# Four graph layers in one kernel: the last layer's marked-row sum moved behind the node loop, its layer-norm squares moved to ScalarE

## The chip, the cores and the metric

The kernel runs on one core of a Trainium2 chip. The metric is the device time of one execution in microseconds (us): 4953.48 in the median of 3 runs (4947.84 to 4955.80). The profile was taken from one execution of 4956.63 us; its instructions span 4954.9 us. The engines are named as the profile names them: PE is TensorE, DVE is VectorE, ACT is ScalarE, POOL is GpSimd, SP is SyncE.

## The reference, cut to what matters

```python
def _layernorm(x, axis=-1, eps=1e-05):
    m = jnp.mean(x, axis=axis, keepdims=True)
    v = jnp.var(x, axis=axis, keepdims=True)
    return (x - m) / jnp.sqrt(v + eps)
...
    h = jnp.maximum(_layernorm(x, axis=-1), 0.0)
    x = x + _L0_gnn_ref(h, edge_weight, edge_index)
    h = jnp.maximum(_layernorm(x, axis=-1), 0.0)
    x = x + _L1_gnn_ref(h, edge_index, L1_gnn_w, L1_gnn_fc_w, L1_gnn_fc_b, L1_gnn_bias)
    h = jnp.maximum(_layernorm(x, axis=-1), 0.0)
    x = x + _L2_gnn_ref(h, edge_index, edge_attr_16, L2_gnn_W1, L2_gnn_b1, L2_gnn_W2, L2_gnn_b2)
    h = jnp.maximum(_layernorm(x, axis=-1), 0.0)
    x = x + _L3_gnn_ref(h, src, dst)
    return x
```

`x` has 100,000 nodes of 32 features, and there are 50,000 edges, sorted by `dst`. Only the last layer, `_L3_gnn_ref`, is touched here. It scales each node's row by one over the root of its out-degree, gathers the rows of `src`, sums them by `dst`, and scales the sums by one over the root of the in-degree:

```python
        out_deg = jnp.clip(jax.ops.segment_sum(ones, src, num_segments=n), 1.0)
        in_deg = jnp.clip(jax.ops.segment_sum(ones, dst, num_segments=n), 1.0)
        x = node_f * jax.lax.rsqrt(out_deg)[:, None]
        agg = jax.ops.segment_sum(x[src], dst, num_segments=n)
        return agg * jax.lax.rsqrt(in_deg)[:, None]
```

## The kernel before, in words

**Tiling.** The edges lie on 128 partitions, 392 on each, and are worked on in 28 chunks of 14 edges per partition (`C = 14`, `CHUNKS = 28`). The nodes lie on the same partitions, 784 on each, and are worked on in 28 chunks of 28 (`NC = 28`). Every engine runs its own program; there is no scheduler. The order on each engine is the order of the code, and the engines meet at semaphores: `take(engine, s)` waits for `s` to reach 1 and lowers it again. On DVE `link` makes each instruction wait for the one before it.

**The last layer.** It begins on POOL with a gather and a scatter of one row, then with 28 times 14 gathers (`gather2`, L459, each gather issued at L384), one for each column of 14 edges, into `got2[0]` and `got2[1]` in turn. POOL may fill a buffer again when DVE has added to `got_used`, which it does at L1834, after it has read the chunk's rows and made the variance. So POOL is at most two chunks ahead.

DVE runs a loop of 14 turns, two chunks in each (`for b in range(2)`). For each chunk it calls two functions one after the other:

- `l3_rows`: waits for the 14 gathers, normalizes the 14 rows (`center`, `root`, `scaled`), scans them over the edges so that sums by `dst` come out (L1840), scales (L1842), adds the residual rows `X3` (L1843), and writes `R8`. Then it multiplies the new part of `R8` by the mark `markD` (L1845), sums the product over the chunk's 14 rows (L1846) and adds that to `fix` (L1847). `markD` is 1 at the last edge of a partition's first segment if that segment reaches back into the partition before; that row's sum is only known when all partitions have been chained.
- `default_rows`: normalizes 28 rows of nodes that no edge reaches, from `node_in` into `node_out`; ACT then stores them.

`center` (L1022) is a sum over 32 features (L1024), a subtraction of the mean (L1025), a square (L1027), a sum (L1028) and the variance (L1029), all on DVE. DVE then adds to `var_ready`; ACT takes the square root (`root`, L667) and adds to `std_ready`; DVE takes the reciprocal (L1035). Beside the roots ACT makes a spread copy of the segment factors for each chunk (`spread`, L711) and issues the store of the node rows (L779). SP loads the node rows ahead.

**After the loop.** DVE waits for the last two stores of node rows and adds to `nodes_done` (L1868). Only then does POOL scatter the 392 columns of `R8` into the output (L387), because these rows overwrite the default ones, and then the one row per partition in `fix`, for which it waits for `fix_ready` to reach 5. DVE meanwhile chains the partitions (`carries`) and finishes `fix` (L1870, L1871).

Of the kernel before, what the change touches and what calls it, by code (L numbers as in the profile page):

```python
# [6 lines left out]
ALU = mybir.AluOpType  # L7
ACT = mybir.ActivationFunctionType
AX = mybir.AxisListType
# [7 lines left out]
F = 32  # L17
# [3 lines left out]
C = 14  # L21
T = 392
CHUNKS = T // C
# [4 lines left out]
NC = ROWS // CHUNKS  # L28
# [20 lines left out]
def build_gnn(nc, x, src, dst, attr, ew, w, fc_w, fc_b, bias, W1, b1, W2, b2, out):  # L49
# [12 lines left out]
    with ExitStack() as ctx:  # L62
# [3 lines left out]
        def sem(name):  # L66
            return ctx.enter_context(nc.semaphore(name))
# [26 lines left out]
        code7, deg_src, markD = (kept[:, q * T:(q + 1) * T] for q in range(1, 4))  # L94
# [12 lines left out]
        fix = sb("fix", [P, RW])  # L107
        fix_c = sb("fix_c", [P, RW])
# [108 lines left out]
        R8 = over(xs_flat, 0, [P, T, F])  # L217
# [10 lines left out]
        with ExitStack() as late:  # L228
# [3 lines left out]
            cen, sqr = (lb(n, [P, NC, F]) for n in ("cen", "sqr"))  # L232
# [11 lines left out]
        sameD, wholeD, lastD, digitD = moreS, base4, lastS, digit4  # L244
# [9 lines left out]
        facx = [then(xs_flat, [P, F, C1]) for _ in range(2)]  # L254
# [7 lines left out]
        best = then(xs_flat, [P, C, F])  # L262
# [4 lines left out]
        def bank(name):  # L267
# [27 lines left out]
        pass_written, pass_loaded, pay_made = sem("pass_written"), sem("pass_loaded"), sem("pay_made")  # L295
        ends_ready, ends_turned, carry_ready, carry_turned = (
            sem("ends_ready"), sem("ends_turned"), sem("carry_ready"), sem("carry_turned"))
        var_ready, std_ready = sem("var_ready"), sem("std_ready")

        hist_hot, hist_free, totals_ready, offset_ready = rank_hot, rank_free, spread_ready, hist_ready  # L300
# [40 lines left out]
        def take(eng, s, n=1):  # L341

            eng.wait_ge(s, n)
            eng.sem_inc(s, -n)  # L344
# [295 lines left out]
        def _(act):  # L640
# [19 lines left out]
            for q in range(2):  # L660
                act.wait_ge(x_half_in, 16 * (q + 1))
                nc.scalar.activation(XS[:, q * T:(q + 1) * T, 0:F], x_half[:, :, :], ACT.Copy).then_inc(x_half_used, 1)

            def root(n, m=1):
                for _ in range(m):
                    take(act, var_ready)
                    nc.scalar.activation(std[:, 0:n], var[:, 0:n], ACT.Sqrt).then_inc(std_ready, 1)  # L667
# [41 lines left out]
            def spread(dest, b, row, c):  # L709
                take(act, fac_used[b])  # L710
                nc.scalar.activation(dest[:, :, 1:C1], row[:, bass.ts(c, C)].unsqueeze(1).to_broadcast([P, F, C]),  # L711
                                     ACT.Copy).then_inc(fac_ready[b], 1)
# [36 lines left out]
            with act.Fori(0, TURNS) as i:  # L749
                for b in range(2):  # L750
                    c = i * 2 + b
# [20 lines left out]
            with act.Fori(0, TURNS) as i:  # L772
                for b in range(2):
                    c = i * 2 + b
                    root(C)
                    spread(facx[b], b, sameD, c)
                    root(NC)
                    take(act, node_ready[b])
                    act.dma_start(ov[:, bass.ts(c, NC), :], node_out[b][:, :, :]).then_inc(node_stored[b], 16)  # L779
# [212 lines left out]
        def _(dve):  # L992
# [3 lines left out]
            def link(ins):  # L996

                chain[0] += 1
                ins.then_inc(dve_chain, 1)
                dve.wait_ge(dve_chain, chain[0])  # L1000

            def chain_end():
                if chain[0]:
                    dve.sem_inc(dve_chain, -chain[0])
                chain[0] = 0
# [6 lines left out]
            def per_row(a, n, f=F):  # L1012

                return a.unsqueeze(2).to_broadcast([P, n, f])
# [3 lines left out]

            ln = [cenA, sqrA]

            def center(src_ap, n):

                cen, sqr = ln
                link(v.tensor_reduce(sums[:, 0:n], src_ap, AX.X, ALU.add))  # L1024
                link(v.scalar_tensor_tensor(out=cen[:, 0:n, :], in0=per_row(sums[:, 0:n], n), scalar=-1.0 / F,  # L1025
                                            in1=src_ap, op0=ALU.mult, op1=ALU.add))
                link(v.tensor_tensor(sqr[:, 0:n, :], cen[:, 0:n, :], cen[:, 0:n, :], ALU.mult))  # L1027
                link(v.tensor_reduce(var[:, 0:n], sqr[:, 0:n, :], AX.X, ALU.add))  # L1028
                link(v.tensor_scalar(var[:, 0:n], var[:, 0:n], 1.0 / F, 1e-5, ALU.mult, ALU.add))  # L1029
                dve.sem_inc(var_ready, 1)  # L1030
# [42 lines left out]
            def carries(op, values, factors, f, back=None):  # L1073

                neutral = 0.0 if op == ALU.add else -BIG
                link(v.tensor_copy(ends[:, 0, 0:f], values))
                v.tensor_copy(ends[:, 1, 0:f], factors.to_broadcast([P, f])).then_inc(dve_chain, 1)
                chain[0] += 1
                if back:
                    link(v.tensor_copy(ends[:, 0, f:2 * f], back[0]))  # L1080
                    v.tensor_copy(ends[:, 1, f:2 * f], back[1].to_broadcast([P, f])).then_inc(dve_chain, 1)
                    chain[0] += 1
                dve.wait_ge(dve_chain, chain[0])
                dve.sem_inc(ends_ready, 1)
                v.memset(carryT[:, :], neutral).then_inc(dve_chain, 1)
                v.memset(carryT_back[:, :], neutral).then_inc(dve_chain, 1)
                chain[0] += 2
                take(dve, ends_turned)
                link(v.tensor_copy(endsT[:, :, :], carry_ps[0:F, 0:2 * P].rearrange("f (a p) -> f a p", a=2)))
                if op == ALU.max:  # L1090
                    link(v.tensor_scalar(endsT[:, 1, :], endsT[:, 1, :], -1.0, BIG, ALU.add, ALU.mult))
                op0 = ALU.mult if op == ALU.add else ALU.add
                ins = v.tensor_tensor_scan(carryT[:, 1:P + 1], endsT[:, 1, :], endsT[:, 0, :], neutral, op0, op)
                if back:

                    ins.then_inc(dve_chain, 1)
                    chain[0] += 1
                    ins = v.tensor_tensor_scan(carryT_back[:, P - 2::-1], endsT[:, 1, P - 1:0:-1],
                                               endsT[:, 0, P - 1:0:-1], neutral, op0, op)
                link(ins)  # L1100
                dve.sem_inc(carry_ready, 1)
                take(dve, carry_turned)
                if back:
                    v.tensor_copy(carry_back[:, :], carry_ps[:, 256 + F:256 + 2 * F]).then_inc(dve_chain, 1)
                    chain[0] += 1
                link(v.tensor_copy(carry[:, :], carry_ps[:, 256:256 + F]))
# [722 lines left out]
            def l3_rows(b, c, i):  # L1829

                cols = bass.ts(c, C)
                landed(got_in[b], i * FULL + FULL * (3 * TURNS + 1))
                center(got2[b][:, :, :], C)
                dve.sem_inc(got_used[b], 1)  # L1834
                root(C)
                link(v.tensor_tensor(std[:, 0:C], std[:, 0:C], deg_src[:, cols], ALU.mult))
                link(v.tensor_copy(fin[b][:, :, 0], segx[1 - b][:, :, C]))
                scaled(columns_of(fin[b]), C)
                take(dve, fac_ready[b])
                link(v.tensor_tensor_scan(flat2(segx[b]), flat2(facx[b]), flat2(fin[b]), 0.0, ALU.mult, ALU.add))  # L1840
                dve.sem_inc(fac_used[b], 1)
                link(v.tensor_tensor(best, columns_of(segx[b]), per_row(rs_in[:, cols], C), ALU.mult))  # L1842
                link(v.tensor_tensor(R8[:, cols, :], best, X3[:, cols, :], ALU.add))  # L1843
                dve.sem_inc(row8_ready, 1)
                link(v.tensor_tensor(best, R8[:, cols, :], per_row(markD[:, cols], C), ALU.mult))  # L1845
                link(v.tensor_reduce(fix_c[:, 0:F], best.rearrange("p c w -> p w c"), AX.X, ALU.add))  # L1846
                link(v.tensor_tensor(fix[:, 0:F], fix[:, 0:F], fix_c[:, 0:F], ALU.add))  # L1847

            def default_rows(b):

                take(dve, node_loaded[b], 16)
                take(dve, node_stored[b], 16)
                link(v.tensor_tensor(node_out[b][:, :, :], node_in[b][:, :, :], per_feature(bias_sb[:, :], NC), ALU.add))
                dve.sem_inc(node_used[b], 1)
                center(node_out[b][:, :, :], NC)
                root(NC)
                scaled(sqr[:, :, :], NC)
                link(v.tensor_tensor(node_out[b][:, :, :], node_out[b][:, :, :], sqr[:, :, :], ALU.add))
                dve.sem_inc(node_ready[b], 1)
# [7 lines left out]
                take(dve, node_stored[b], 16)  # L1867
            dve.sem_inc(nodes_done, 1)  # L1868
            carries(ALU.add, segx[1][:, :, C], wholeD[:, T - 1:T], F)
            link(v.tensor_tensor(fix[:, 0:F], fix[:, 0:F], gain[:, :], ALU.add))  # L1870
            link(v.scalar_tensor_tensor(out=fix[:, 0:F], in0=carry[:, :], scalar=fix_std[:, 0:1], in1=fix[:, 0:F],  # L1871
                                        op0=ALU.mult, op1=ALU.add))
# [33 lines left out]
```

## Time and profile before

| | |
|---|---|
| median of 3 runs | 4953.48 us |
| the profiled execution | 4956.63 us, span 4954.9 us |
| DVE busy over the span | 2966.5 us (60%) |
| POOL busy over the span | 3276.4 us (66%) |
| ACT busy over the span | 766.2 us (15%) |
| the chain that ended last, as the page has it | POOL 8%; issue 3%; DVEq 0% |
| last layer, first gather of a chunk | 3850.39 us |
| last layer, DVE's loop | 3869.21 to 4437.2 us |
| final scatter | from 4440.42 us to the end |

The page divides the span into 40 slices of about 124 us. The last layer's loop takes slices 31 to 35 and part of the 36th, the final scatter the last four. A chain that is followed back from the last instruction stops at the first scatter, since that one waited for a semaphore that DVE's own queue raised; for what lies before it the waits of the engines have to be read by themselves.

### The profile page before, as it was taken

The page shows a single profiled execution, that of the slowest core. Times are in us where ns is not written, and L with a number is a line of the kernel's source. Part 1 is how long each engine was busy: PE and PEld are TensorE (multiplying, and loading weights), DVE is VectorE, ACT ScalarE, POOL GpSimd, SP SyncE. Part 2 cuts the span into 40 slices and gives each one's busy share as a digit, 9 for nine tenths or more (in the row PEclk, how much of TensorE's full clock was granted, in tenths as well). Part 3 has the DMA queues.
Part 4 walks back from the last instruction along what each step waited for, and adds up shares of the span by engine and source line. Part 5 has one row for each costly group of instructions (what it writes and reads, how often), then busy time and mean ns, then how long its engine had stood idle before and what let it go on. Part 6 is the DMA issues. An engine that isn't in the chain of part 4 may idle for free. (4 is left out here: it accounts for less than half of the span.)

```text
span 4954.9 us, 41861 instructions
## 1 busy us (share of the span) xinstructions
PE 1536.9 (31%) x10560; PEld 1164.4 (24%) x10560; DVE 2966.5 (60%) x7494; ACT 766.2 (15%) x1449; POOL 3276.4 (66%) x3172
## 2 busy tenths in 40 slices
PE   7735413555655530000005455145555000000000
PEld 2112103554545530000005444033444000000000
DVE  8857746888888869993463242266555688860000
ACT  1001112332333310000001111033333000000000
POOL 0067776777777763887736777776563777747777
PEclk9867756787887765555555555565555555555555
DMA  6121141111111121011100000111111122210000
GB/s 241 66 73 27 27 141 40 39 43 39 43 41 39 43 82 63 11 12 13 13 6 23 23 25 23 31 46 45 45 44 32 51 60 56 56 41 13 13 13 12
DMA packets 151641, 216.98 MB, mean 44 GB/s; under 512 B 56970, under 2 KB 129554, under 8 KB 149394
## 3 DMA queue, kind: packets, MB, share of 16 engines
q1 hardware_dynamic: 46770, 147.28, 8.6%
q0 software_dynamic: 100672, 54.93, 7.3%
q10 hardware_dynamic: 4032, 12.85, 0.7%
q8 instruction: 68, 1.11, 0.1%
q14 instruction: 99, 0.81, 0.1%
HBM read 119.83 MB, written 111.05 MB: 47 GB/s over the span
## 5 line engine op out<-in xcount | busy, mean ns | idle before, releaser
L384 POOL DMA_INDIRECT XS<-x_table,idx_i x784 | 883.7, 1127 | 355.4 <-issue 236.0
L384 POOL DMA_INDIRECT got<-x_table,dst_i x392 | 385.0, 982 | 379.6 <-DMA x_table<-XS 248.2
L387 POOL DMA_INDIRECT x_table<-put,row_i x392 | 407.3, 1039 | 221.9 <-issue 123.3
L384 POOL DMA_INDIRECT XS<-x2s_table,kept x392 | 404.1, 1031 | 219.1 <-issue 116.0
L387 POOL DMA_INDIRECT out_dram<-XS,kept x392 | 379.6, 968 | 168.8 <-issue 127.2
L384 POOL DMA_INDIRECT got<-aug_table,src_i x392 | 396.6, 1012 | 134.8 <-issue 119.2
L387 POOL DMA_INDIRECT pay_table<-put,XS x392 | 404.8, 1033 | 119.5 <-issue 119.5
L790 PE MATMUL carry_ps<-ident,ends 128*32 128x128 f32 x8 | 3.0, 372 | 1437.2 <-PEq L344 1437.2
L863 PE MATMUL J_ps<-hot_lo,hot_hi 128*128 128x392 f16 x1584 | 362.3, 367 | 247.8 <-DVE hot_lo L1282 247.8
L790 PEld LDWEIGHTS carry_ps<-ident,ends 128*32 128x32 f32 x8 | 0.8, 101 | 1438.1 <-issue 1438.1
L895 PE MATMUL J_ps<-XS 128*128 128x196 f16 x1584 | 185.0, 281 | 435.8 <-PEq L344 435.4
L667 ACT ACTIVATE std<-var 128x14 f32<-128x14 f32 (+1 forms) x169 | 37.2, 220 | 1632.8 <-ACTq L344 1632.7
L895 PEld LDWEIGHTS J_ps<-XS 128*128 128x128 f16 x1584 | 156.2, 110 | 452.2 <-issue 446.9
L1282 DVE TENSOR_SCALAR hot_lo<-iota_row,lo_c 128x392 f16<-128x392 f16 x792 | 255.5, 323 | 0.0
L1024 DVE TENSOR_REDUCE sums<-XS 128x28 f32<-128x896 f32 (+1 forms) x113 | 108.7, 962 | 219.9 <-DMA XS<-x_table,idx_i 194.5
L863 PEld LDWEIGHTS J_ps<-hot_lo,hot_hi 128*128 128x128 f16 x1584 | 121.1, 106 | 489.5 <-DVE hot_lo L1282 453.6
L1281 DVE TENSOR_SCALAR hot_hi<-iota_row,hi_c 128x256 f16<-128x256 f16 x792 | 229.2, 289 | 9.4
L1672 DVE TENSOR_TENSOR put<-HD,XS 128x448 f32<-128x448 f32 x28 | 25.5, 910 | 304.4 <-DVEq L344 304.4
L1423 DVE SCALAR_TENSOR_TENSOR XS<-XS 128x128 f32<-128x128 f32 (+3 forms) x396 | 195.1, 544 | 0.0
L904 PE MATMUL past_ps<-XS 128*128 128x196 f16 x1584 | 186.0, 265 | 0.0
L934 PE MATMUL past_ps<-ident,HD 128*128 128x128 f32 x392 | 103.7, 428 | 217.2 <-PEq L344 217.2
L965 PE MATMUL past_ps<-ident,XS 128*81 128x128 f32 x224 | 55.1, 427 | 366.6 <-PEq L344 366.6
(375 smaller groups left out, 4946.6 us busy)
## 6 DMA issues: line engine op xcount, KB each, us to landing
XS<-key_rows SPq DMA_DIRECT2D x99, 256.0 KB
x_table<-XS SPq DMA_DIRECT2D x1, 14112.0 KB, 34.9
aug_table<-XS SPq DMA_DIRECT2D x1, 14112.0 KB, 38.2
HD<-in_x_dram SPq DMA_DIRECT2D x2, 6272.0 KB, 21.9
x_table<-in_x_dram SPq DMA_DIRECT2D x1, 12544.0 KB, 53.5
XS<-x_table,idx_i POOLq DMA_INDIRECT x784, 2.4
XS<-x_table SPq DMA_DIRECT2D x28, 448.0 KB, 3.4
out_dram<-XS ACTq DMA_DIRECT2D x28, 448.0 KB, 2.6
```

The source lines that it names most:

```text
L384: return pool.indirect_dma_start(dest, None, table, bass.IndirectOffsetOnAxis(ap=rows, axis=0))
L387: return pool.indirect_dma_start(table, bass.IndirectOffsetOnAxis(ap=rows, axis=0), data, None)
L667: nc.scalar.activation(std[:, 0:n], var[:, 0:n], ACT.Sqrt).then_inc(std_ready, 1)
L863: t = nc.tensor.matmul(J_ps[q][:, 0:LO2], hot_hi[g % 4][:, q * P:(q + 1) * P], hot_lo[g % 4][:, :], start=False, stop=True, skip_group_che ...
L895: t = nc.tensor.matmul(J_ps[q // 2][:, (q % 2) * LO:(q % 2 + 1) * LO], A_hi[(k % 2) * 4 + j][:, q * P:(q + 1) * P], A_lo[(k % 2) * 4 + j], ...
L904: t = nc.tensor.matmul(past[j], hotT[j][:, q * P:(q + 1) * P], table[:, q * LO:(q + 1) * LO], start=(n == 0), stop=(n == 7), skip_group_ch ...
L934: t = nc.tensor.transpose(past_ps[g % 2][:, (j - j0) * P:(j - j0 + 1) * P], prod[:, j, :, :].rearrange("p h f -> p (h f)"), ident[:, :])
L965: t = nc.tensor.transpose(turn_banks[g][0:CAT, (j - j0) * P:(j - j0 + 1) * P], cat[:, j, :], ident[:, :])
L1024: link(v.tensor_reduce(sums[:, 0:n], src_ap, AX.X, ALU.add))
L1281: v.tensor_scalar(hot_hi[g % 4][:, :], iota_row[:, 0:2 * P], hi_c[:, j:j + 1], None, ALU.is_equal)
L1282: v.tensor_scalar(hot_lo[g % 4][:, :], iota_row[:, 0:LO2], lo_c[:, j:j + 1], None, ALU.is_equal).then_inc(hist_hot, 1)
L1423: ins = v.scalar_tensor_tensor(out=junkA[j], in0=keyrow[k % 2][:, 0:n], scalar=key_c[:, t:t + 1], in1=mask4[:, 4 * P - n:4 * P], op0=ALU.i ...
```

## The change

There are two edits, both in the last layer. First, the three DVE instructions on `markD` leave `l3_rows` and stand in a loop of their own over the 28 chunks, behind `nodes_done` and `carries`, that is beside POOL's final scatter. Second, `center` gets an argument: in the last layer DVE does not square the centered rows but adds to `cen_ready`; ACT squares them (`square`) and adds to `sqr_ready`. The spread copy on ACT now stands between the square and the root of the 14 rows.

```diff
+            def square(n):
+                take(act, cen_ready)
+                nc.scalar.activation(sqr[:, 0:n, :], cen[:, 0:n, :], ACT.Square).then_inc(sqr_ready, 1)
+
...
                     c = i * 2 + b
+                    square(C)
+                    spread(facx[b], b, sameD, c)
                     root(C)
-                    spread(facx[b], b, sameD, c)
+                    square(NC)
                     root(NC)
...
-                link(v.tensor_tensor(sqr[:, 0:n, :], cen[:, 0:n, :], cen[:, 0:n, :], ALU.mult))
+                if squares_on_act:
+                    dve.sem_inc(cen_ready, 1)
+                    take(dve, sqr_ready)
+                else:
+                    link(v.tensor_tensor(sqr[:, 0:n, :], cen[:, 0:n, :], cen[:, 0:n, :], ALU.mult))
...
                 dve.sem_inc(row8_ready, 1)
-                link(v.tensor_tensor(best, R8[:, cols, :], per_row(markD[:, cols], C), ALU.mult))
-                link(v.tensor_reduce(fix_c[:, 0:F], best.rearrange("p c w -> p w c"), AX.X, ALU.add))
-                link(v.tensor_tensor(fix[:, 0:F], fix[:, 0:F], fix_c[:, 0:F], ALU.add))
...
             dve.sem_inc(nodes_done, 1)
             carries(ALU.add, segx[1][:, :, C], wholeD[:, T - 1:T], F)
+            chain_end()
+            with dve.Fori(0, CHUNKS) as c:
+                cols = bass.ts(c, C)
+                link(v.tensor_tensor(best, R8[:, cols, :], per_row(markD[:, cols], C), ALU.mult))
+                link(v.tensor_reduce(fix_c[:, 0:F], best.rearrange("p c w -> p w c"), AX.X, ALU.add))
+                link(v.tensor_tensor(fix[:, 0:F], fix[:, 0:F], fix_c[:, 0:F], ALU.add))
+                chain_end()
             link(v.tensor_tensor(fix[:, 0:F], fix[:, 0:F], gain[:, :], ALU.add))
```

On DVE, in the loop of the last layer, the end of one chunk's `l3_rows` and the start of `default_rows` (L1853) stand so before:

```order
L1840 SCALAR_TENSOR_TENSOR XS<-XS 128x480 [waits dve_chain,fac_ready0]
L1842 ISA [waits dve_chain]
L1842 TENSOR_TENSOR XS<-XS,tailS 128x448
L1843 ISA [waits dve_chain]
L1843 TENSOR_TENSOR XS<-XS,HD 128x448
L1845 ISA [waits dve_chain]
L1845 TENSOR_TENSOR XS<-XS,kept 128x448
L1846 TENSOR_REDUCE fix_c<-XS 128x32 [waits dve_chain]
L1847 TENSOR_TENSOR fix<-fix,fix_c 128x32 [waits dve_chain]
L1853 TENSOR_TENSOR XS<-XS,bias_sb 128x896 [waits dve_chain,node_loaded0,node_stored0]
L1024 TENSOR_REDUCE sums<-XS 128x28 [waits dve_chain]
L1025 SCALAR_TENSOR_TENSOR cen<-sums,XS 128x896 [waits dve_chain]
```

The same place in the changed kernel, whose lines are numbered some ten higher (L1853, L1854 and L1861 were L1842, L1843 and L1853), up to the variance of the node rows:

```order
L1851 SCALAR_TENSOR_TENSOR XS<-XS 128x480 [waits dve_chain,fac_ready0]
L1853 ISA [waits dve_chain]
L1853 TENSOR_TENSOR XS<-XS,tailS 128x448
L1854 ISA [waits dve_chain]
L1854 TENSOR_TENSOR XS<-XS,HD 128x448
L1861 TENSOR_TENSOR XS<-XS,bias_sb 128x896 [waits dve_chain,node_loaded0,node_stored0]
L1031 TENSOR_REDUCE sums<-XS 128x28 [waits dve_chain]
L1032 SCALAR_TENSOR_TENSOR cen<-sums,XS 128x896 [waits dve_chain]
L1039 TENSOR_REDUCE var<-sqr 128x28 [waits dve_chain,sqr_ready]
L1040 TENSOR_SCALAR var<-var 128x28 [waits dve_chain]
```

The three instructions on the marks and the square are gone from here, and the sum of the squares waits for ACT. Behind the loop and behind `carries`, whose last row is the first one here, DVE now has:

```order
L1117 COPY carry<-carry_ps 128x32 [waits dve_chain,carry_turned]
L1879 UNCONDITIONAL_BRANCH [waits dve_chain]
L1879 ISA
L1881 ISA
L1881 TENSOR_TENSOR XS<-XS,kept 128x448
L1882 TENSOR_REDUCE fix_c<-XS 128x32 [waits dve_chain]
L1883 TENSOR_TENSOR fix<-fix,fix_c 128x32 [waits dve_chain]
L1879 REGISTER_ALU [waits dve_chain]
L1879 COMPARE_AND_BRANCH
L1885 TENSOR_TENSOR fix<-fix,gain 128x32
```

These are the same three instructions, run 28 times. On ACT one chunk of the last layer's loop stands so before:

```order
L667 ACTIVATE std<-var 128x14 [waits var_ready]
L711 ISA [waits fac_used0]
L711 ACTIVATE XS<-moreS 128x32x14
L667 ACTIVATE std<-var 128x28 [waits var_ready]
L779 ISA [waits node_ready0]
L779 DMA out_dram<-XS 128x896
```

And so in the changed kernel (L672 is the root, L716 the spread, L786 the store):

```order
L667 ACTIVATE sqr<-cen 128x448 [waits cen_ready]
L716 ISA [waits fac_used0]
L716 ACTIVATE XS<-moreS 128x32x14
L672 ACTIVATE std<-var 128x14 [waits var_ready]
L667 ACTIVATE sqr<-cen 128x896 [waits cen_ready]
L672 ACTIVATE std<-var 128x28 [waits var_ready]
L786 ISA [waits node_ready0]
L786 DMA out_dram<-XS 128x896
```

Two squares are added for each chunk, the spread copy stands ahead of the root, and no load of a function table stands in the loop.

## Rows read from the trace of the kernel before

**Rows 1.** Waits of POOL in the last layer: us in total, times, longest us
```profile
POOL XS L384 <- DVEq L1834: 20.8, 14, 1.9
```

**Rows 2.** Timeline, POOL: start us, us, line, op [idle before, releaser]
```profile
3850.39 0.97 POOL L384 DMA_INDIRECT XS<-x_table,idx_i  x1 [1.40 <-DMA x_table<-fix_x,fix_row]
...
4116.40 0.94 POOL L384 DMA_INDIRECT XS<-x_table,idx_i  x1 [1.85 <-DVEq L1834]
...
4440.42 0.99 POOL L387 DMA_INDIRECT out_dram<-XS,kept  x1 [41.58 <-DVEq L1868]
```

**Rows 3.** Timeline, DVE, the loop's first instruction and one chunk in its middle
```profile
3869.21 0.62 DVE L1024 TENSOR_REDUCE sums<-XS 128x14 f32<-128x448 f32 x1 [20.43 <-DMA XS<-x_table,idx_i]
...
4133.85 0.63 DVE L1025 SCALAR_TENSOR_TENSOR cen<-sums,XS 128x448 f32<-128x448 f32 x1
...
4135.17 0.62 DVE L1028 TENSOR_REDUCE var<-sqr 128x14 f32<-128x448 f32 x1
...
4141.00 0.62 DVE L1843 TENSOR_TENSOR XS<-XS,HD 128x448 f32 x1 [0.15 <-DVE XS L1842]
...
4143.94 1.09 DVE L1853 TENSOR_TENSOR XS<-XS,bias_sb 128x896 f32<-128x896 f32 x1 [0.29 <-DVEq L344]
...
4146.30 1.09 DVE L1025 SCALAR_TENSOR_TENSOR cen<-sums,XS 128x896 f32<-128x896 f32 x1
...
4148.56 1.09 DVE L1028 TENSOR_REDUCE var<-sqr 128x28 f32<-128x896 f32 x1
```

**Rows 4.** Timeline, the last DVE instruction of the loop
```profile
4436.14 1.09 DVE L1858 TENSOR_TENSOR XS<-XS,sqr 128x896 f32<-128x896 f32 x1
```

**Rows 5.** Timeline, a root on ACT in an even chunk, handed over and back
```profile
4156.42 0.17 DVE L1029 TENSOR_SCALAR var<-var 128x14 f32<-128x14 f32 x1
4156.78 0.21 ACT L667 ACTIVATE std<-var 128x14 f32<-128x14 f32 x1 [6.52 <-ACTq L344]
4157.14 0.24 DVE L1035 RECIPROCAL std<-std 128x14 f32<-128x14 f32 x1 [0.54 <-DVEq L344]
```

**Rows 6.** Groups over the loop (3868 to 4438 us): count | busy, mean ns | idle before
```profile
L384 POOL DMA_INDIRECT XS<-x_table,idx_i x378 | 397.5, 1052 | 133.8 <-issue 112.9 <-DVEq L1834 20.8
...
L1853 DVE TENSOR_TENSOR XS<-XS,bias_sb 128x896 f32<-128x896 f32 x28 | 30.6, 1092 | 8.0 <-DVEq L344 8.0
...
L1842 DVE TENSOR_TENSOR XS<-XS,tailS 128x448 f32<-128x448 f32 x28 | 25.3, 904 | 6.6 <-DVE XS L1840 6.6
...
L711 ACT ACTIVATE XS<-moreS 128x448 f32 x28 | 16.2, 577 | 0.0
```

**Rows 7.** Groups of ACT over the whole span, by form
```profile
L662 ACT ACTIVATE XS<-HD 128x12544 f32<-128x12544 f32 x2 | 21.3, 10661 | 38.7 <-DMA HD<-in_x_dram 38.7
```

**Rows 8.** Timeline, POOL, a gather that starts during DVE's sum at 4148.56
```profile
4148.65 0.94 POOL L384 DMA_INDIRECT XS<-x_table,idx_i  x1 [0.30 <-issue]
```

**Rows 9.** Timeline, a gather that starts during a DVE instruction with two inputs
```profile
4150.77 1.09 DVE L1041 SCALAR_TENSOR_TENSOR sqr<-cen,std 128x896 f32<-128x896 f32 x1
...
4151.15 1.53 POOL L384 DMA_INDIRECT XS<-x_table,idx_i  x1 [0.30 <-issue]
```

**Rows 10.** Timeline, ACT's store and the next root, in an odd chunk
```profile
4133.23 0.34 ACTq L779 DMA_DIRECT2D out_dram<-XS  x1
...
4135.82 0.17 DVE L1029 TENSOR_SCALAR var<-var 128x14 f32<-128x14 f32 x1
4136.26 0.22 ACT L667 ACTIVATE std<-var 128x14 f32<-128x14 f32 x1 [6.05 <-ACTq L344]
```

**Rows 11.** Timeline, the counting loop of the first layer: ACT copies what PE turned
```profile
1039.61 0.38 PE L886 MATMUL hotT_ps<-ident,XS 128*128 128x128 f16 x4
...
1040.11 0.60 ACT L683 ACTIVATE XS<-hotT_ps 128x512 f16<-128x512 f16 x1 [0.26 <-ACTq L344]
1040.51 0.38 PE L886 MATMUL carry_ps<-ident,XS 128*128 128x128 f16 x4
...
1041.11 0.60 ACT L683 ACTIVATE XS<-carry_ps 128x512 f16<-128x512 f16 x1 [0.40 <-ACTq L344]
```

More of the change, by code:

```diff
@@ L297, in build_gnn @@
             sem("ends_ready"), sem("ends_turned"), sem("carry_ready"), sem("carry_turned"))
+        cen_ready, sqr_ready = sem("cen_ready"), sem("sqr_ready")
         var_ready, std_ready = sem("var_ready"), sem("std_ready")
@@ L1019, in _, with center @@
             ln = [cenA, sqrA]
-            def center(src_ap, n):
+            def center(src_ap, n, squares_on_act=False):
                 cen, sqr = ln
@@ L1832, in l3_rows @@
                 landed(got_in[b], i * FULL + FULL * (3 * TURNS + 1))
-                center(got2[b][:, :, :], C)
+                center(got2[b][:, :, :], C, True)
                 dve.sem_inc(got_used[b], 1)
@@ L1854, in default_rows @@
                 dve.sem_inc(node_used[b], 1)
-                center(node_out[b][:, :, :], NC)
+                center(node_out[b][:, :, :], NC, True)
                 root(NC)
```

## The prediction, as it was put on record

> **What bounds the kernel now.** I read the page's chain first. It names nothing but POOL's final scatters, because the first of them waited for DVE: it began at 4440.42 us after 41.58 us of idling [rows 2]. So the end of the kernel is the end of DVE's last-layer loop, plus about 3 us for the last two stores, plus a scatter phase of some 508 us that POOL works through without a wait. Whatever shortens the loop shortens the kernel by as much.
>
> Next I read who is late inside the loop. DVE starts it at 3869.21 [rows 3] and ends it at 4436.14 + 1.09 = 4437.23 [rows 4]: 568.0 us for 28 chunks, 20.29 each. Its timeline has no long gap after the first. POOL, which gathers ahead, waits for DVE 14 times for 20.8 us in all [rows 1], the first time at 4116.40 [rows 2]. DVE is the bound, and POOL is only a little faster. How little can be read: POOL began its first gather at 3850.39 and would have begun chunk 14 at 4116.40 - 1.85 + 0.30 = 4114.85, had it not had to wait. That is 264.5 us for 14 chunks. A gather alone takes 0.94 us with 0.31 us of issue behind it (112.9 us over 364 gaps) [rows 6, 8], so a chunk of 14 takes 17.5 us undisturbed. The first chunk had no DVE beside it; the other 13 took (264.5 - 17.5) / 13 = 19.0 us each. The reader should keep the three paces: DVE 20.29, POOL beside a busy DVE 19.0, POOL alone 17.5.
>
> **Edit 1, the marked rows.** Between the end of L1843 (4141.00 + 0.62) and the start of L1853 (4143.94) lie 2.32 us [rows 3]. Afterwards the 0.29 us of idling ahead of L1853 stay, for its two further waits, and the addition to `row8_ready` joins them, which I put at 0.05. That removes 1.98 us from each chunk, 55.4 us in all. The work comes back beside the scatter, where it has 508 us of cover: 28 passes of about 2.7 us (0.62, 0.90, 0.19, and the turn of a loop) are 75 us, so `fix` is ready some 400 us before its scatter is due. What it costs there is what it does to POOL (below).
>
> **Edit 2, the squares.** For 14 rows, the time from the end of the subtraction (4133.85 + 0.63) to the sum of squares (4135.17) is 0.69 us; for 28 rows, from 4146.30 + 1.09 to 4148.56, it is 1.17 us [rows 3]. Afterwards each holds a hand-over to ACT, the square, and a hand-over back. The hand-overs are read at a root: 4156.42 + 0.17 to 4156.78 is 0.19, 4156.78 + 0.21 to 4157.14 is 0.15, together 0.34 [rows 5]. The trace has no square on ACT; its price is that of a copy of the same size: 0.577 us for 448 elements [rows 6], and 10.661 us for 12544 [rows 7]. The line through both gives 0.834 ns an element and 0.95 us for 896. So 0.92 replaces 0.69 and 1.29 replaces 1.17: this edit adds 0.35 us to each chunk, 9.8 us in all. It does not shorten the path, since DVE waits for ACT where it used to square. The spread copy that now stands between square and root takes 0.58 us, while DVE needs about 0.15 + 0.62 + 0.03 + 0.17 for the sum and the variance before it asks for the root: covered, with 0.4 us to spare. Behind the waiting sum on DVE stands the whole rest of the chunk, and POOL's permission at L1834.
>
> **The sum, and what is late next.** DVE alone would need 20.29 - 1.98 + 0.35 = 18.66 us a chunk. That is below POOL's 19.0. So the gathers become the bound, and the pace of POOL decides, which depends on DVE. A gather that starts while a DVE instruction with two inputs runs is held until nearly its end: one that began 0.71 us before the end of L1041 took 1.53 instead of 0.94, that is 0.59 more [rows 9]. One that began 0.99 us before the end of a reduction took 0.94 [rows 8]. Over the loop this makes 1052 - 944 = 108 ns a gather, 1.5 us a chunk [rows 6], which agrees with 19.0 - 17.5.
>
> The Trainium skill bears on this. Its page "SBUF — State Buffer", section "Who interferes with whom", says that a DVE instruction with two SBUF inputs shares a read interface with GpSimd, and the rows agree. The same section says that such an instruction did not stall a DMA of GpSimd, since writing descriptors needs the write interface (it calls this inferred); by that rule the gathers would take 17.5 us a chunk beside any two-input work, and DVE would stay the bound. The gather at 4151.15 speaks against it [rows 9].
>
> What remains per chunk after the change are five two-input instructions of about 1.1 us (L1025, L1041, L1853, L1858 on 28 rows, and the scan), two of 0.90 and two of 0.62 [rows 3, 6]. If gathers met them at any moment alike, one of length d would cost (d - 0.12)^2 / (2 x 1.25) on average: 5 x 0.38 + 2 x 0.24 + 2 x 0.10 = 2.6 us. By the same sum the kernel before would lose 3.1, and it loses 1.5, since the two engines fall into a step in which many gathers start just behind an instruction. If that step is kept, the loss is 1.2 and POOL's pace 18.7; if it is broken, 2.6 and 20.1. The new idle stretches of DVE shift the step, so I take the middle, 19.4. DVE starts a chunk 18.8 us after its first undisturbed gather, so the last chunk starts at 3869.2 + 27 x 19.4 = 4393.0, and ends 18.4 later, at 4411.4 instead of 4437.2: 25.8 us saved. The ends are 18.7 (44.7 saved) and 20.1 (6.9 saved).
>
> In the scatter phase, of the three moved instructions only L1845's product has two inputs of size. It can hold one scatter for at most 0.62 - 0.12 = 0.50 us in each pass: 0 to 14 us, 28 x 0.10 = 3 us if the meeting is random, which I take. The profiled execution took 4956.63 us: 4956.6 - 25.8 + 3 = 4933.8. It lay 3.15 us above the median of the runs, so I predict 4931 us.
>
> **Rivals.**
> *DVE stays the bound.* Either the gathers keep their step or are not held at all. Then the loop saves 28 x 1.63 = 45.6 us and the time is 4911. For it: the product with the marks is gone, and so are both squares, all two-input. Against it: the loss now is 1.5 a chunk with DVE as slow as 20.29.
> *ACT is not free after its store.* In 13 odd chunks the root began 3.03 us after ACT's store and 0.27 us after the variance, against 0.19 in even chunks [rows 5, 10]. If this 0.08 means that ACT could do nothing for 3.03 us after a store, then the first square, due 0.19 after 4134.48, would begin at 4136.26, 1.6 us late; in even chunks, which begin 0.55 later, 1.05 late. Averaged, DVE's pace would be 19.97, the gain 9 us and the time 4948. Against it: in the counting loop one copy begins 0.22 us after its transposes end, and its neighbour 0.12, with no store near [rows 11]; such a lag seems to hang on the place in the code.
> *Slower.* If POOL's scatters were held through every instruction of the new loop (0.62 + 0.90 + 0.19 = 1.7 us a pass, 48 us), the time would be 4956.6 - 25.8 + 48 - 3 = 4976. It decides from 0.92 us a pass. Rows 8 speak against it: a reduction holds nothing.
> *The change loads tables.* If the square needed its own function table, each turn would pay for loads. The built order has no load in the loop, so I give this nothing of its own.
>
> **How the numbers follow.** POOL's pace becomes the bound, 4931: 0.63, with its own range 4914 to 4950. DVE stays the bound, 4911: 0.22. ACT late after its store, 4948: 0.06. Slower: 0.03. The remaining 0.06 is for a broken step and the dearer scatter together (-6.9 + 14, 4960), or a change that the runs can't tell. About 0.2%, 10 us, is what a measurement can tell here. That makes faster 0.86, the same 0.10, slower 0.04. The range 4908 to 4946 leaves out the last cases and the edge of the first.
>
> **What would show it.** The distance from L1843's to L1853's successors falls from 2.94 to about 0.96 us (start to start); the squares on ACT last 0.58 and 0.95 us; the first instruction of a chunk on DVE waits for gathers, some 0.7 us in most chunks, and POOL waits for L1834's successor no more; the mean gather lies near 1.08 us; POOL's first scatter starts near 4415. If DVE never waits for a gather, the first rival holds. If a square starts 3 us after ACT's store, the second. If the scatters beside the new loop are longer than 1.4 us on average, the third.

## The result and the profile after

The changed kernel takes 4924.07 us in the median of 7 runs (4914.53 to 4936.25). Measured beside it the kernel before took 4962.19 us (7 runs, 4947.84 to 4971.73). The ratio is 0.9932, with a 95% interval of 0.9912 to 0.9953, so the change makes the kernel 0.7% faster. The prediction said 4931 us, within 4908 to 4946, and faster with a chance of 0.86.

The page after, of an execution of 4924.07 us with a span of 4922.3 us. The first row gives each engine's busy time, its share of the span and its instructions; the last is the chain that ended last:

```profile
PE 1539.4 (31%) x10560; PEld 1166.5 (24%) x10560; DVE 2919.9 (59%) x7438; ACT 806.7 (16%) x1505; POOL 3277.4 (67%) x3172
...
POOL 8%; issue 3%; DVEq 0%
```

DVE lost 46.6 us of busy time, ACT gained 40.5, and POOL stayed as it was. The chain reads as before, final scatters and nothing else, and says as little about the loop. So I read the last layer's own edges from the timelines. This one is of DVE and POOL after the change (start us, us, engine, line, operation, idle before and its releaser). The rows answer to [rows 2 to 4]:

```profile
3845.88 0.97 POOL L385 DMA_INDIRECT XS<-x_table,idx_i  x1 [1.39 <-DMA x_table<-fix_x,fix_row]
...
3864.55 0.62 DVE L1031 TENSOR_REDUCE sums<-XS 128x14 f32<-128x448 f32 x1 [20.27 <-DMA XS<-x_table,idx_i]
...
4402.24 1.09 DVE L1866 TENSOR_TENSOR XS<-XS,sqr 128x896 f32<-128x896 f32 x1
...
4406.52 0.99 POOL L388 DMA_INDIRECT out_dram<-XS,kept  x1 [23.63 <-DVEq L1876]
```

DVE's loop runs from 3864.55 to 4402.24 + 1.09 = 4403.33: 538.8 us instead of 568.0. POOL idles 23.63 us ahead of the first scatter instead of 41.58 [rows 2]. The span shrank by 32.6 us, and it divides so:

| stretch | before | after | saved |
|---|---|---|---|
| start to the first gather of a chunk | 3850.39 | 3845.88 | 4.5 |
| first gather to DVE's loop | 18.82 | 18.67 | 0.15 |
| DVE's loop | 568.0 | 538.8 | 29.2 |
| loop's end to the first scatter | 3.19 | 3.19 | 0 |
| first scatter to the end | 514.4 | 515.8 | -1.4 |

The first line is no work of the change, which touches nothing there. Over the ten profiles of this study that point lies anywhere from 3834.7 to 3859.0 us. It is the reason why below the length of the loop is compared rather than the span.

Next the waits in the last layer after the change (engine, tile and line, releaser: us in total, times, longest us). They answer to [rows 1]:

```profile
DVE var L1039 <- DVEq L345: 62.0, 56, 2.2
...
DVE sums L1031 <- DMA XS<-x_table,idx_i: 43.7, 16, 20.3
DVE std L1046 <- DVEq L345: 30.3, 56, 0.5
POOL out_dram L388 <- DVEq L1876: 23.6, 1, 23.6
```

The row of before in which POOL waited for DVE's permission, 14 times, has no successor. In its place DVE waits for gathers: 43.7 us, of which 20.3 are the start and 23.4 fall on 15 later chunks. The bound has changed sides. `DVEq L345` in the first and third row is the wait for ACT through `take`.

The groups over the gathers and the loop (3840 to 4440 us): count | busy, mean ns of one | idle before. They answer to [rows 6]:

```profile
L385 POOL DMA_INDIRECT XS<-x_table,idx_i x392 | 414.3, 1057 | 124.1 <-issue 122.7 <-DMA x_table<-fix_x,fix_row 1.4
...
L667 ACT ACTIVATE sqr<-cen 128x896 f32<-128x896 f32 x28 | 26.6, 949 | 260.6 <-ACTq L345 260.6
...
L667 ACT ACTIVATE sqr<-cen 128x448 f32<-128x448 f32 x28 | 16.1, 576 | 175.6 <-ACTq L345 175.6
```

The gathers and their issue take 414.3 + 122.7 = 537.0 us for 28 chunks. With 17.5 us for the first, the other 27 took 19.2 us each. POOL's pace and DVE's loop now agree.

The timeline of one chunk boundary shows both the new hand-over and why a gather is slow:

```profile
4122.53 0.62 DVE L1854 TENSOR_TENSOR XS<-XS,HD 128x448 f32 x1 [0.15 <-DVE XS L1853]
4123.52 1.14 DVE L1861 TENSOR_TENSOR XS<-XS,bias_sb 128x896 f32<-128x896 f32 x1 [0.37 <-DVEq L345]
4123.54 0.95 POOL L385 DMA_INDIRECT XS<-x_table,idx_i  x1 [0.30 <-issue]
...
4125.93 1.09 DVE L1032 SCALAR_TENSOR_TENSOR cen<-sums,XS 128x896 f32<-128x896 f32 x1
4126.05 1.80 POOL L385 DMA_INDIRECT XS<-x_table,idx_i  x1 [0.30 <-issue]
4127.20 0.95 ACT L667 ACTIVATE sqr<-cen 128x896 f32<-128x896 f32 x1 [9.21 <-ACTq L345]
4128.15 0.94 POOL L385 DMA_INDIRECT XS<-x_table,idx_i  x1 [0.30 <-issue]
4128.30 1.08 DVE L1039 TENSOR_REDUCE var<-sqr 128x28 f32<-128x896 f32 x1 [1.27 <-DVEq L345]
...
4133.03 0.34 ACTq L786 DMA_DIRECT2D out_dram<-XS  x1
4133.85 0.62 DVE L1031 TENSOR_REDUCE sums<-XS 128x14 f32<-128x448 f32 x1 [1.12 <-DMA XS<-x_table,idx_i]
4134.51 0.62 DVE L1032 SCALAR_TENSOR_TENSOR cen<-sums,XS 128x448 f32<-128x448 f32 x1
4135.31 0.58 ACT L667 ACTIVATE sqr<-cen 128x448 f32<-128x448 f32 x1 [5.30 <-ACTq L345]
...
4136.03 0.62 DVE L1039 TENSOR_REDUCE var<-sqr 128x14 f32<-128x448 f32 x1 [0.90 <-DVEq L345]
```

Three things are to be read. From L1854 to L1861 it is 0.99 us start to start, where 2.94 us stood before. The square of 28 rows, handed over and back, takes 1.28 us (4127.02 to 4128.30), where 1.17 stood. And the gather at 4126.05, which began 0.97 us before the end of a subtraction, took 1.80 us. The next one, beside no DVE instruction with two inputs, took 0.94. In the whole trace the 392 gathers take 44 us more than 0.94 us each, and all of that falls on gathers that began inside a DVE instruction with two inputs; none of the 72 that began inside one with a single input took over 0.96 us.

### The profile page after: what moved, and what is told of

Its sections match the earlier page's. It is cut to its first block and busy times, and to the rows that moved or that the text cites. A ratio compares the mean times of both kernels' runs of the same rounds, so it can differ in the third digit from the quotient of the medians.

```text
span 4922.3 us, 42143 instructions
## 1 busy us (share of the span) xinstructions
PE 1539.4 (31%) x10560; PEld 1166.5 (24%) x10560; DVE 2919.9 (59%) x7438; ACT 806.7 (16%) x1505; POOL 3277.4 (67%) x3172
## 5 line engine op out<-in xcount | busy, mean ns | idle before, releaser
L672 ACT ACTIVATE std<-var 128x14 f32<-128x14 f32 (+1 forms) x169 | 37.3, 220 | 1127.9 <-ACTq L345 1127.8
```

## The experiments

The loop of DVE and the mean of the 392 gathers in every profile, from the same rows as above. "DVE waits" is its time on gathers after the first chunk; "POOL waits" is POOL's for DVE's permission, both in us:

| kernel | loop, us | mean gather, ns | DVE waits | POOL waits |
|---|---|---|---|---|
| before | 568.0 | 1048 | 0 | 20.8 |
| squares only | 579.1 | 1055 | 0 | 29.1 |
| marks only | 545.1 | 1070 | 42.5 | 0 |
| both (after) | 538.8 | 1057 | 23.4 | 0 |
| both, again | 540.3 | 1062 | 25.9 | 0 |
| both, no mark loop | 547.8 | 1078 | 36.2 | 0 |
| both, small operands in PSUM | 522.2 | 984 | 0 | 0 |
| the same, again | 522.0 | 982 | 0 | 0 |
| marks and PSUM, squares on DVE | 519.7 | 1009 | 10.4 | 0 |
| PSUM, two layer norms interleaved | 503.4 | 973 | 52.1 | 0 |

**Marks only** (label marks_only). The squares stay on DVE and ACT's program is the old one; only the three mark instructions move.

```diff
-                center(got2[b][:, :, :], C, True)
+                center(got2[b][:, :, :], C)
...
-                center(node_out[b][:, :, :], NC, True)
+                center(node_out[b][:, :, :], NC)
```

> Edit 1 alone: the marked rows are summed beside the scatter, the squares stay on DVE. DVE alone would need 20.29 - 1.98 = 18.31 us a chunk. If the gathers are the bound of the changed kernel (my theory), the 0.35 us that the squares' hand-over costs DVE is hidden in it, and DVE's loop lasts about as long as in the changed kernel, 538.8 us: 530 to 548, a time within 10 us of the changed kernel's 4924, with a wait of DVE for gathers of about 1 us a chunk. If DVE's own path were the bound, the loop would last 28 x 18.31 = 513 us and the time would be some 25 us below the changed kernel's.

Measured: 4932.87 us, ratio 0.9949 (0.9933 to 0.9966). The waits on gathers:

```profile
DVE sums L1029 <- DMA XS<-x_table,idx_i: 62.9, 27, 20.4
```

The loop is 545.1 us, 22.9 shorter than before. This edit by itself makes POOL the bound, and DVE waits for gathers in 26 of 27 chunks. Its gathers are the slower ones, 1070 ns. What the second edit adds on top is 5 to 6 us of loop, by these single profiles. The two times, 4932.87 against 4924.07, can't be told apart.

**Squares only** (squares_only). The three mark instructions go back into `l3_rows`.

```diff
                 dve.sem_inc(row8_ready, 1)
+                link(v.tensor_tensor(best, R8[:, cols, :], per_row(markD[:, cols], C), ALU.mult))
+                link(v.tensor_reduce(fix_c[:, 0:F], best.rearrange("p c w -> p w c"), AX.X, ALU.add))
+                link(v.tensor_tensor(fix[:, 0:F], fix[:, 0:F], fix_c[:, 0:F], ALU.add))
```

> Edit 2 alone: the squares go to ACT, the marked rows stay in each chunk. Here DVE is the bound, so the hand-over shows: 0.25 us more for 14 rows and 0.11 for 28, 0.36 a chunk, 20.65 a chunk, a loop of 578 us against 568.0 before, and a time about 10 us above the kernel before. The rival is the arithmetic of busy time: 0.63 + 1.10 us of DVE work are taken away in each chunk, which would shorten the loop by 48 us.

Measured: 4968.61 us, ratio 1.0018 (1.0004 to 1.0032), and a loop of 579.1 us. The time is 7.7 us above the kernel before (4960.89, measured beside it), where about 10 was expected. POOL waits for DVE:

```profile
POOL XS L385 <- DVEq L1845: 29.1, 18, 2.0
```

DVE is the bound, and the loop grew by 11.1 us, 0.40 a chunk; the hand-overs were put at 0.35. So the edit by itself is a small loss of loop time, as its price says. The same edit is a gain where POOL is the bound, since the 0.35 then falls into time that DVE would wait anyway, and two instructions that held gathers are gone: in marks_only's trace 11 gathers began inside a square and took 7.0 us more than 0.94 each.

**No mark loop** (no_mark_sum). The sum over the marked rows is left out altogether, so that the scatters run beside an idle DVE. The kernel then lacks a part of the result.

```diff
-            with dve.Fori(0, CHUNKS) as c:
-                cols = bass.ts(c, C)
...
-                chain_end()
```

> The changed kernel without the new loop over the marks; the sum over the marked rows is left out. It measures what the new loop costs beside the scatter. By the rule that only an instruction with two inputs holds POOL, the product (28 x 0.63 us) costs 1 to 4 us: the mean scatter falls from 0.972 to 0.968 us and the time from 4924 by 1 to 4 us, which three rounds can't tell. By the rival (every instruction holds it) it would fall by 14 to 48 us.

Measured: 4932.44 us, ratio 0.9948 (0.9932 to 0.9965). The stretch from the first scatter to the end is 515.6 us against 515.8, and the mean scatter 971 ns against 972. So the 28 passes beside the scatters cost next to nothing. Scatter by scatter the traces show how little: with the mark loop exactly three scatters take over 1.0 us (1.36 to 1.41, so about 1.2 us in all), in each of the seven profiles that have it there, and in the three without it there is none. What I had not expected is the loop: 547.8 us, 9 longer than after, although the instructions in it are the same. The trace places these 9 us: the gathers are busy 8.2 us longer in all, and the gaps between them are 1.6 us longer. 22 gathers instead of 15 were held by the subtraction of 28 rows (L1032). Why they fall so isn't shown.

**After once more** (after_again), the changed kernel unaltered, to see whether that 9 us is scatter between executions.

> The changed kernel once more, for a second profile. In the first the loop lasted 538.8 us; in the kernel without the sum over the marks, whose loop has the same instructions, it lasted 547.8. If the pace is set by the step in which gathers and two-input instructions of DVE meet, the loop of one kernel is not the same twice: anything from 530 to 550 us. The rival is that a kernel's loop repeats within 1 us, and that the 9 us came from the place of its code: then 538.8 again.

Measured: 4931.57 us, ratio 0.9945 (0.9926 to 0.9964). Its loop is 540.3 us, 1.5 from the first. So these two profiles of the same kernel repeat the loop closely, and not anywhere from 530 to 550 as I had expected. The 9 us belong to the kernel without the mark loop, or to what its executions have in common. Two profiles and one don't settle which.

**Small operands in PSUM** (small_in_psum). In the last layer the row sums, the reciprocal roots, the bias, the in-degree scale and the spread factors live in PSUM. Most DVE instructions with two inputs then read only one from SBUF. Both edits are in. ACT now writes its roots and spread factors to PSUM, and DVE copies the bias and the in-degree scale there ahead of the loop.

```diff
+        sums_p, std_p, bias_p, rs_p = J_ps[0][:, 0:NC], J_ps[1][:, 0:NC], past_ps[0][:, 0:F], past_ps[1][:, 0:T]
+        facp = [t[:, 0:F * C1].rearrange("p (f t) -> p f t", t=C1) for t in (hotT_ps, hid_ps)]
...
-                link(v.tensor_tensor_scan(flat2(segx[b]), flat2(facx[b]), flat2(fin[b]), 0.0, ALU.mult, ALU.add))
+                link(v.tensor_tensor_scan(flat2(segx[b]), (hotT_ps, hid_ps)[b][:, 0:F * C1], flat2(fin[b]), 0.0, ALU.mult, ALU.add))
...
-                link(v.tensor_tensor(best, columns_of(segx[b]), per_row(rs_in[:, cols], C), ALU.mult))
+                link(v.tensor_tensor(best, columns_of(segx[b]), per_row(rs_p[:, cols], C), ALU.mult))
...
-                link(v.tensor_tensor(node_out[b][:, :, :], node_in[b][:, :, :], per_feature(bias_sb[:, :], NC), ALU.add))
+                link(v.tensor_tensor(node_out[b][:, :, :], node_in[b][:, :, :], per_feature(bias_p, NC), ALU.add))
```

> The changed kernel with the small operands of the last layer in PSUM: sums, std, the bias row, the in-degree factors and the spread factors. Each instruction with two inputs but the residual sum of 14 rows and the last sum of 28 then has one input in SBUF and one in PSUM. If two SBUF inputs are what holds the gathers (my theory), the mean gather falls from 1.057 to 0.94 to 0.99 us, POOL needs 17.5 to 18.1 us a chunk, DVE is the bound again at 18.66 plus what its PSUM operands cost (0 to 0.4), and its loop lasts 522 to 534 us against 538.8: 5 to 16 us faster than the changed kernel. If any instruction with two inputs holds them, wherever they lie, the gathers stay at 1.05 us and the loop at 539 us or more.

Measured: 4922.68 us, ratio 0.9931 (0.9913 to 0.9948), and a loop of 522.2 us. Its timeline shows four gathers, each begun inside a DVE instruction:

```profile
4118.32 1.09 DVE L1871 TENSOR_TENSOR XS<-XS,past_ps 128x896 f32<-128x896 f32 x1 [0.37 <-DVEq L347]
4119.08 0.95 POOL L387 DMA_INDIRECT XS<-x_table,idx_i  x1 [0.30 <-issue]
...
4125.25 1.09 DVE L1058 SCALAR_TENSOR_TENSOR sqr<-cen,J_ps 128x896 f32<-128x896 f32 x1
4125.33 0.95 POOL L387 DMA_INDIRECT XS<-x_table,idx_i  x1 [0.31 <-issue]
4126.37 1.09 DVE L1876 TENSOR_TENSOR XS<-XS,sqr 128x896 f32<-128x896 f32 x1
4126.58 1.70 POOL L387 DMA_INDIRECT XS<-x_table,idx_i  x1 [0.30 <-issue]
...
4136.20 0.63 DVE L1864 TENSOR_TENSOR XS<-XS,HD 128x448 f32 x1 [0.15 <-DVE XS L1863]
4137.20 1.09 DVE L1871 TENSOR_TENSOR XS<-XS,past_ps 128x896 f32<-128x896 f32 x1 [0.37 <-DVEq L347]
4137.34 0.95 POOL L387 DMA_INDIRECT XS<-x_table,idx_i  x1 [0.31 <-issue]
```

At 4125.33 a gather begins 1.01 us before the end of an instruction that reads `cen` and a PSUM tile, and takes 0.95. At 4126.58 the next begins 0.88 us before the end of one that reads two SBUF tiles, and takes 1.70. So what holds a gather is the second SBUF input, not the length of the instruction nor that it has two inputs. Of the nine two-input instructions of size in a chunk only two still read SBUF twice, and all 38 gathers that took over 1.0 us begin in one of these two (the residual sum L1864 and the last sum L1876). Into the other seven 113 gathers fell with over 0.26 us of the instruction left, and none took over 0.97. DVE never waits for a gather after the first, so it is the bound again, at 522.2 / 28 = 18.65 us a chunk. That is what the prediction gave for DVE alone, 18.66. The instructions themselves cost the same with the operand in PSUM: L1058 on 28 rows has a mean of 1088 ns, where [rows 6] have 1092 for its kind. ACT's spread copy became 31 ns shorter (530 against 561), and DVE's waits for the roots 1.6 us shorter in all.

**The same once more** (psum_again), beside the next two.

> The kernel with the small operands in PSUM once more. Its loop is bound by DVE and lasted 522.2 us. By the theory DVE waits for no gather, so the loop repeats within 1.5 us: 521 to 524. If chance also rules here, it differs by 5 us and more.

Measured: 4917.82 us, ratio 0.9918 (0.9896 to 0.9940), and a loop of 522.0 us, within 0.2 us of the first.

**Marks and PSUM, with the squares back on DVE** (marks_psum). With the gathers no longer held, are the hand-overs worth having?

```diff
-                    square(C)
-                    spread(facx[b], b, sameD, c)
-                    root(C)
-                    square(NC)
-                    root(NC)
+                    root(C, std=std_p)
+                    spread(facp[b], b, sameD, c)
+                    root(NC, std=std_p)
```

> Edit 1 with the small operands in PSUM, the squares back on DVE. The squares' instructions read one operand twice from SBUF, so gathers are held by three kinds of instructions more than none: 28 rows' square, 14 rows' square, and the two sums. DVE alone needs 18.31 to 18.35 us a chunk. If the gathers keep below that (mean under 1.00 us), the loop lasts 513 to 516 us, 7 to 9 less than with the squares on ACT (522.2), since the hand-over is no longer hidden by anything. If the squares hold the gathers enough to make POOL the bound again, the loop lasts 520 to 535 and moving the squares pays.

Measured: 4905.07 us, ratio 0.9896 (0.9874 to 0.9917), and a loop of 519.7 us. It is 2.4 us shorter than with the squares on ACT, where I had expected 7 to 9 less, or no less than 520. POOL is the bound again: its gathers take 25 us more than 0.94 each, against 15 in small_in_psum. Of that only 3.3 us belong to 14 gathers that began inside a square. The rest is the two sums with two SBUF inputs, which hold 22.4 us instead of 14.8, since the gathers now fall otherwise against them. Here a gather begins 0.37 us before the end of a square, and DVE waits for gathers again:

```profile
4126.75 0.62 DVE L1040 TENSOR_TENSOR sqr<-cen 128x448 f32<-128x448 f32 x1
4127.00 1.19 POOL L387 DMA_INDIRECT XS<-x_table,idx_i  x1 [0.30 <-issue]
...
DVE J_ps L1033 <- DMA XS<-x_table,idx_i: 29.2, 14, 18.8
```

The square reads the same tile as both inputs, and it holds a gather as an instruction on two tiles does. The run's time is better than psum_again's by more than 2.4 us can give; with spreads of 7 to 9 us a run and a first gather at 3847.3 against 3859.0, I don't read the rest as an effect of the edit.

**Two layer norms interleaved** (interleaved), with PSUM as above. In each chunk both subtractions run first, then both sums of squares, then both scalings. ACT squares and takes roots of the one set of rows while DVE works on the other. The node rows' work is still in the same chunk, and the 14 rows have their own `cen`, `sqr`, `sums` and `std`.

```diff
+                center_rows(got2[b][:, :, :], C, sums_c, cen_c)
                 dve.sem_inc(got_used[b], 1)
...
+                link(v.tensor_tensor(node_out[b][:, :, :], node_in[b][:, :, :], per_feature(bias_p, NC), ALU.add))
+                dve.sem_inc(node_used[b], 1)
+                center_rows(node_out[b][:, :, :], NC, sums_p, cen)
+                variance(C, sqr_c, var_c)
+                variance(NC, sqr, var)
+                take(dve, std_ready)
+                link(v.reciprocal(std_c[:, 0:C], std_c[:, 0:C]))
```

> The changed kernel with small operands in PSUM, and the two layer norms of a chunk interleaved on DVE: while ACT squares the 14 rows, DVE adds the bias to the 28 rows and centers them, and so on. The waits for ACT (62 us for the squares and 30 us for the roots over the loop) then have work beside them, and DVE needs about 16.0 us a chunk. POOL at 17.5 us and what the two sums with two SBUF inputs hold it (0.3 to 0.6) becomes the bound: 27 x 18.0 + 16 = 502 us for the loop, 495 to 510, against 522.2, and a time about 35 us under the changed kernel's loop share, near 4890. If the hand-overs do not overlap, the loop stays at 520.

Measured: 4889.12 us (4886.05 to 4892.52), ratio 0.9866 (0.9845 to 0.9887), and a loop of 503.4 us. Its waits:

```profile
DVE y_ps L1855 <- DMA XS<-x_table,idx_i: 71.0, 28, 18.9
...
DVE var L1863 <- DVEq L348: 7.2, 28, 0.3
DVE J_ps L1894 <- DVEq L348: 7.2, 28, 0.3
DVE sums L1863 <- DVEq L348: 7.2, 28, 0.3
```

The waits for squares fell from 62.0 to 14.4 us, since ACT's time is covered. What is left of each is the hand-over of 0.26 us. DVE now waits 52.1 us for gathers in 27 chunks. POOL is the bound at 973 ns a gather, near its 944 alone: (504.6 - 17.5) / 27 = 18.0 us a chunk, where 17.5 would be undisturbed. Here 504.6 us is from the first gather at 3843.39 to the end of the last at 4347.96. This version is faster than both kernels of the case, and little is left to gain from DVE in this loop: POOL's 28 chunks at 17.5 us alone would be 490.

## Why the prediction was right, and where it was off

- **What bounds the kernel.** Right. The first scatter follows DVE's loop by the same 3.19 us, and the scatter phase hardly moved.
- **Edit 1, 1.98 us a chunk.** Right: 2.32 us between the end of the one instruction and the start of the next became 0.37, where 0.34 was said.
- **Edit 2, 0.35 us a chunk.** Right. The squares take 576 and 949 ns (0.577 and 0.95 said), and the stretches 0.90 and 1.28 us (0.92 and 1.29 said). The experiment with this edit alone lost 0.40 a chunk. That the copy of a given size gave the price of the square held to within 1 ns.
- **DVE alone, 18.66 us a chunk.** The prediction's kernel never ran at it. It was measured at 18.65 in small_in_psum, where DVE waited for no gather.
- **POOL becomes the bound.** Right, and for the reason given. In the kernel with the small operands in PSUM DVE has the same work in the same order, the gathers are held for 15 us instead of 44, and the loop is 16.6 us shorter.
- **POOL's pace, 19.4 us.** This term was mis-sized by under 0.2 a chunk: it is 19.2. The choice was the middle between a kept step (18.7) and a broken one (20.1), so that it came so near is in part luck. Mean gather 1057 ns, where 1.08 us was said. The sum for gathers met at random gives 3.2 us for the kernel before by its own terms, where 3.1 was written; the ends of the range don't move by it. The loop saves 29.2 us, not 25.8; 3.4 us is the whole error of the loop. That the middle was a choice and not a reading shows in the 9 us by which no_mark_sum differs with the same instructions in its loop: the step in which the two engines fall isn't to be had from a mean.
- **The scatter phase, 3 us.** Too dear. The stretch grew by 1.4, but it is as long in the kernels that have no mark loop there (515.6 in no_mark_sum and in squares_only), so most of that isn't the loop's work. What the loop does is to hold three scatters, 1.2 us in all. A pass takes 2.43 us on average over the 28 (the first 2.46, 4412.27 - 4409.81 in the rows below), where 2.7 was said.
- **The rest of the difference.** 4931 was said for the median and 4924.07 came. Of the 7 us, 3.4 are the loop and 1.6 the scatter phase; the 2 that remain are the part ahead of the last layer, which moves by more than that from one profile to the next. That the two times lie so near is in part luck. The forecast took 22.5 us off a median of 4953.48, and beside the changed kernel the kernel before had 4962.19: between the medians lie 38.1 us (23 to 44 by the interval). By the one pair of profiles the stretches that the change touches account for 28 of them; for the rest no work of the change is known.

The timeline of DVE and POOL beside the scatter, after:

```profile
4409.81 0.63 DVE L1881 TENSOR_TENSOR XS<-XS,kept 128x448 f32 x1 [0.46 <-DVEq L1011]
4410.47 0.90 DVE L1882 TENSOR_REDUCE fix_c<-XS 128x32 f32<-128x448 f32 x1
4411.41 0.19 DVE L1883 TENSOR_TENSOR fix<-fix,fix_c 128x32 f32<-128x32 f32 x1
4412.27 0.63 DVE L1881 TENSOR_TENSOR XS<-XS,kept 128x448 f32 x1 [0.67 <-DVEq L1011]
...
4415.36 0.90 DVE L1882 TENSOR_REDUCE fix_c<-XS 128x32 f32<-128x448 f32 x1
4415.47 0.96 POOL L388 DMA_INDIRECT out_dram<-XS,kept  x1 [0.30 <-issue]
...
4426.84 0.62 DVE L1881 TENSOR_TENSOR XS<-XS,kept 128x448 f32 x1 [0.63 <-DVEq L1011]
4426.93 1.37 POOL L388 DMA_INDIRECT out_dram<-XS,kept  x1 [0.30 <-issue]
```

**The rivals.** "DVE stays the bound" (4911) fell: DVE waits 23.4 us for gathers. "ACT is not free after its store" fell. In the boundary shown with the result the store stands at 4133.03 and the square begins at 4135.31, 2.28 us later and not 3.03, and 0.18 us after the subtraction's end. "Slower" fell with the row at 4415.47: a scatter begun 0.79 us before the end of a reduction takes 0.96. The mean in the profile is 972 ns where the rival needed over 1.4 us. The product does hold a scatter: the one at 4426.93, begun 0.53 us before its end, takes 1.37. Only three are held so, and they are among the six longest pieces of the chain after the change (start us, us, what):

```profile
4426.93 1.37 POOL out_dram L388
4443.89 1.38 POOL out_dram L388
4460.86 1.36 POOL out_dram L388
4551.38 2.98 issue
4697.94 2.97 issue
4844.49 2.98 issue
```

The other three are gaps of POOL that belong to no wait.

The inferred rule of the Trainium skill (page "SBUF — State Buffer", section "Who interferes with whom"), that a DVE instruction with two SBUF inputs does not stall a DMA of GpSimd, does not hold for these indirect ones: the gather at 4126.58 took 1.70, and the one inside a square 1.19. Whether the held part is the writing of descriptors or the reading of the index tile `idx_i` in SBUF, these runs don't show. The same section's statement that a DVE instruction with at most one SBUF input does not contend with GpSimd agrees with the gather of 0.95 us at 4125.33.

## What to carry to other kernels

Where two engines run at nearly the same pace, work out both paces by themselves before pricing an edit: the first edit took 2.0 us a chunk from DVE and the loop got only 0.8 of it, since the other engine was only 1.3 us a chunk faster. When that other engine issues indirect transfers, look at what it shares with the first: giving one operand of seven of the nine two-input instructions a place in PSUM was worth 16.6 us in this loop and cost DVE nothing. And a hand-over to a second engine pays when there is other work to stand in its time (interleaved, loop 522 to 503 us), and is a loss where the first engine waits for it (squares only, 11 us more).

## What the runs showed that I had not expected

- A single PSUM operand frees the gathers fully: begun 1.01 us before the end of a two-input instruction they take 0.95 us, against 1.80 for one begun 0.97 us before the end with both inputs in SBUF. The wait of a held gather is what remains of the instruction less about 0.12 us (0.97 gave 0.86 more than 0.94, 0.88 gave 0.76, 0.37 gave 0.25). For the scan it is less about 0.19 us, and for the scaling of 14 rows less about 0.24.
- A gather that begins at the same moment as the instruction isn't held; the instruction is lengthened instead. In the boundary shown with the result the gather at 4123.54 began 0.02 us after a two-input instruction of 1.1 us and took 0.95, while that instruction took 1.14. In that trace, the one of the changed kernel, 21 gathers began within 0.045 us of the start of a two-input instruction on 28 rows, and none was held; these instructions took 1.15 us on average, the others 1.09.
- One tile read as both inputs holds a gather too: 1.19 us for one begun 0.37 us before the end of a square.
- The part ahead of the last layer, the same in every kernel here, ends anywhere within 24 us between profiles, while the loop behind it repeats to 0.2 us (522.2 and 522.0) or 1.5 us (538.8 and 540.3).
- POOL has gaps of up to 3.3 us between two gathers for which the profile names nothing but issue. Those of 2.98 us in the final scatter are shown above, 147 us apart. Their cause was not looked for, and it stays open, as does the 9 us of the loop without the mark loop behind it.
